# Column-block loads of the softmax stacks, and a lead of maxima built over five pairs

## The diff under test

Stacks and values are loaded in four blocks of 512 columns, with a semaphore for each block and head. From the third pair of a group on, each pair's plan has one "load" of one head's block of the next group (keys' high part twice by one broadcast DMA, keys' low part, three query parts; with the last head of a block its 512 rows of values). The first group's blocks are loaded at the start, block by block, the queries of blocks 0 and 1 on ScalarE's queue. TensorE waits for the block that it comes to. `RAMP` goes from 12 to 5. The diff:

```diff
--- before.py
+++ after.py
@@ -52,7 +52,7 @@
 TQ = QB // P
 TAKES = HG * TQ * NQ * (NQ + 1) // 2 + NQ
 LEAD = 74
-RAMP = 12
+RAMP = 5
 ORDER = ("takes", "add", "scores", "takes", "scores", "scores", "takes", "scores", "values0", "sums", "takes",
          "takes", "scores", "takes", "scores", "scores", "takes", "values1", "scores", "takes")
 
@@ -1015,6 +1015,8 @@
                 j, r = u // 2, u % 2
                 if q < NQ:
                     plan.append(("scores", q, i, j, r))
+                if u == 5 and 2 <= p < 2 + NQ * HG and not last:
+                    plan.append(("load", (p - 2) // HG, (p - 2) % HG))
                 if behind and r == 1:
                     if before[1] == 0 and (p > 1 or not first):
                         plan += {0: [("finish", ended), ("invert", ended, 0)], 1: [("invert", ended, 1)], 2: [("invert", ended, 2)]}.get(j, [])
@@ -1084,8 +1086,8 @@
         consts = sem("consts_loaded")
         masks_ready = sem("masks_ready")
         ones_ready = sem("ones_ready")
-        stack_loaded = [[sem(f"stack_loaded{b}{j}") for j in range(HG)] for b in range(2)]
-        v_loaded = [sem(f"v_loaded{b}") for b in range(2)]
+        stack_loaded = [[[sem(f"stack_loaded{b}{c}{j}") for j in range(HG)] for c in range(NQ)] for b in range(2)]
+        v_loaded = [[sem(f"v_loaded{b}{c}") for c in range(NQ)] for b in range(2)]
         max_done = sem("max_done")
         max_taken = sem("max_taken")
         neg_ready = sem("neg_ready")
@@ -1106,7 +1108,7 @@
         UNITS = PAIRS * HG * 2
         pair_at = {x: n for n, x in enumerate(pairs)}
         pair_at[(-1, 2 * NQ - 1)] = -1
-        STACK_LOADS = 6
+        STACK_LOADS = 5
         MASKS = 5
 
         def used(at, count):
@@ -1123,6 +1125,21 @@
             if isinstance(n, int) and n * count + at <= 0:
                 return
             eng.wait_ge(sem, (n * count + at) * per)
+
+        def load_k(eng, n, b, c, j):
+            rows, cols = bass.ds(n * P + j * D, D), slice(c * QB, (c + 1) * QB)
+            eng.dma_start(k_st[b][j][0:2 * D, cols].bitcast(F32),
+                          g.k_hi[rows, cols].unsqueeze(0).to_broadcast([2, D, QB])).then_inc(stack_loaded[b][c][j], 16)
+            eng.dma_start(k_st[b][j][2 * D:R, cols].bitcast(F32), g.k_lo[rows, cols]).then_inc(stack_loaded[b][c][j], 16)
+
+        def load_q(eng, n, b, c, j):
+            rows, cols = bass.ds(n * P + j * D, D), slice(c * QB, (c + 1) * QB)
+            for i, part in enumerate((g.q_hi, g.q_lo, g.q_hi)):
+                eng.dma_start(q_st[b][j][i * D:(i + 1) * D, cols].bitcast(F32), part[rows, cols]).then_inc(stack_loaded[b][c][j], 16)
+
+        def load_v(eng, n, b, c):
+            eng.dma_start(v[b][:, c * TQ:(c + 1) * TQ, :],
+                          g.v[c * QB:(c + 1) * QB, bass.ds(n * P, P)].rearrange("(t p) n -> p t n", p=P)).then_inc(v_loaded[b][c], 16)
 
         def run(eng, group):
 
@@ -1136,17 +1153,8 @@
 
             @block.sync
             def _(sp):
-                def load(n, b):
-                    for j in range(HG):
-                        rows = bass.ds(n * P + j * D, D)
-                        for i, part in enumerate((g.k_hi, g.k_hi, g.k_lo)):
-                            sp.dma_start(k_st[b][j][i * D:(i + 1) * D, :].bitcast(F32), part[rows, :]).then_inc(stack_loaded[b][j], 16)
-                        for i, part in enumerate((g.q_hi, g.q_lo, g.q_hi)):
-                            sp.dma_start(q_st[b][j][i * D:(i + 1) * D, :].bitcast(F32), part[rows, :]).then_inc(stack_loaded[b][j], 16)
-                    sp.dma_start(v[b][:], g.v[:, bass.ds(n * P, P)].rearrange("(t p) n -> p t n", p=P)).then_inc(v_loaded[b], 16)
 
                 def group(n, b, m, plan):
-                    last = isinstance(n, int) and n == G - 1
                     for item in plan:
                         if item[0] == "turn":
 
@@ -1158,18 +1166,24 @@
                                 sp.dma_start(stack[R:R + 1, cols].rearrange("o (t p) -> o t p", p=P).bitcast(F32),
                                              shift[j * TQ:(j + 1) * TQ, :].bitcast(F32)).then_inc(shift_loaded, 16)
                             reach(sp, shift_loaded, n, NQ, q + 1, 16 * HG)
-                            if isinstance(n, int) and n == 0 and q == 1:
-                                load(1, 1)
+                        elif item[0] == "load":
+                            _, c, j = item
+                            load_k(sp, n + 1, 1 - b, c, j)
+                            load_q(sp, n + 1, 1 - b, c, j)
+                            if j == HG - 1:
+                                load_v(sp, n + 1, 1 - b, c)
                         elif item[0] == "store":
                             q = item[1]
                             of = n if q >= 0 else n - 1
                             reach(sp, hT_ready, n, NQ, q + 1)
                             sp.dma_start(g.hT[bass.ds(of * P, P), q % NQ * QB:(q % NQ + 1) * QB], hT[q % 2][:]).then_inc(hT_stored[q % 2], 16)
-                            if q < 0 and not last:
-
-                                load(n + 1, 1 - b)
-
-                load(0, 0)
+
+                for c in range(NQ):
+                    for j in range(HG):
+                        load_k(sp, 0, 0, c, j)
+                        if c >= 2:
+                            load_q(sp, 0, 0, c, j)
+                    load_v(sp, 0, 0, c)
                 run(sp, group)
                 for b in range(2):
                     sp.wait_ge(hT_stored[b], 16 * G * NQ // 2)
@@ -1186,10 +1200,10 @@
                         if kind == "max":
                             _, q, j, t, p, _ = item
                             own = b if q < NQ else 1 - b
-                            if q % NQ == 0 and t == 0:
+                            if t == 0 and p == 0:
 
                                 uses = m + 1 if q < NQ or b == 0 else m + 2
-                                pe.wait_ge(stack_loaded[own][j], 16 * STACK_LOADS * uses)
+                                pe.wait_ge(stack_loaded[own][q % NQ][j], 16 * STACK_LOADS * uses)
                             tile = TQ * (q % NQ) + t
                             width = min(QB, P * (tile + 1) - p * QB)
                             ins = nc.tensor.matmul(bank[:, 0:width], q_st[own][j][0:R, tile * P:(tile + 1) * P],
@@ -1229,8 +1243,9 @@
                             if r == 0:
                                 if i == 0:
                                     reach(pe, sums_out, 2 * n, NQ, 2 * q - 1)
-                                    if q == 0:
-                                        pe.wait_ge(v_loaded[own], 16 * (m + 1))
+                                if i == 2 * (q % NQ):
+                                    uses = m + 1 if q >= 0 or b == 1 else m
+                                    pe.wait_ge(v_loaded[own][q % NQ], 16 * uses)
                             for j in range(HG):
                                 ins = nc.tensor.matmul(psO[j * D:(j + 1) * D, first:QB], v[own][:, 2 * i + r, j * D:(j + 1) * D],
                                                        probs[i % 2][j][:, r, first:QB], start=(i == 0 and r == 0),
@@ -1277,6 +1292,9 @@
 
                 for tile, name in ((ident, "c_ident"), (later, "c_later"), (laterT, "c_laterT")):
                     act.dma_start(tile[:], g.ins[name]).then_inc(consts, 16)
+                for c in range(2):
+                    for j in range(HG):
+                        load_q(act, 0, 0, c, j)
                 run(act, group)
 
             @block.gpsimd
```

## The computation

```python
q = (xn @ Wq.T).reshape(b, s, NUM_HEADS, HEAD_DIM)
k = (xn @ Wk.T).reshape(b, s, NUM_HEADS, HEAD_DIM)
v = (xn @ Wv.T).reshape(b, s, NUM_HEADS, HEAD_DIM)
attn = jnp.einsum('bqhd,bkhd->bhqk', q, k) * (1.0 / np.sqrt(HEAD_DIM))
attn = jnp.where(jnp.tril(jnp.ones((s, s), bool))[None, None], attn, -jnp.inf)
attn = jax.nn.softmax(attn, axis=-1)
h = jnp.einsum('bhqk,bkhd->bqhd', attn, v).reshape(b, s, hid)
```

## The kernel as it stood

| what | us |
|---|---|
| time, median of 3 | 2008.04 |
| the profiled execution's own time | 2011.94 |
| its span | 2010.3 |
| TensorE (PE) busy | 1777.4 (88%) |
| VectorE (DVE) busy | 1016.1 (51%) |
| ScalarE (ACT) busy | 752.9 (37%) |
| GpSimd (POOL) busy | 593.1 (30%) |
| first and last start of a "max" matmul | 473.4, 1078.7 |
| first and last start of a "scores" matmul | 500.9, 1134.6 |

### Its profile

One profiled execution on the slowest core, in us unless ns is written; L12 is line 12 of the kernel. 1 busy time (PEld: TensorE's weight loads), 2 busy tenths in 40 slices (PEclk: granted clock), 3 DMA queues, 4 the chain that ended last, 5 costly groups with the idle time before them and its releaser, 6 DMA issues. The chain is left out here.

```text
span 2010.3 us, 30237 instructions
## 1 busy us (share of the span) xinstructions
PE 1777.4 (88%) x10496; PEld 1272.7 (63%) x10497; DVE 1016.1 (51%) x1987; ACT 752.9 (37%) x1378; POOL 593.1 (30%) x528
## 2 busy tenths in 40 slices
PE   6999988994999979979999578699999999999960
PEld 5888877992544434444444266487877887878750
DVE  5666654223776766656674158514144144242428
ACT  3222224330255545545556433314144244142411
POOL 2422110002266646646667546100000000000015
PEclk9999998995599989989999889799999999999985
DMA  5222233547600060070000185504044144040128
GB/s 211 75 74 100 74 122 131 178 157 181 134 25 7 21 138 12 1 158 6 7 12 12 45 303 203 213 31 162 26 156 150 46 153 158 31 156 28 35 76 279
DMA packets 106708, 205.28 MB, mean 102 GB/s; under 512 B 11648, under 2 KB 45568, under 8 KB 103424
## 3 DMA queue, kind: packets, MB, share of 16 engines
q1 hardware_dynamic: 82640, 126.41, 20.9%
q0 software_dynamic: 17792, 67.11, 9.0%
q10 hardware_dynamic: 6192, 10.69, 1.4%
HBM read 135.89 MB, written 68.16 MB: 102 GB/s over the span
## 5 line engine op out<-in xcount | busy, mean ns | idle before, releaser
L1268 ACT ACTIVATE sa_probs<-sa_psS 128x512 f32<-128x512 f32 (+1 forms) x640 | 322.7, 558 | 337.0 <-PE sa_psS L1220 175.5
L1295 POOL TENSOR_TENSOR sa_pair_sum<-sa_probs 128x512 f32<-128x512 f32 (+1 forms) x320 | 369.3, 1169 | 258.3 <-ACT sa_probs L1268 256.9
L1329 DVE TENSOR_REDUCE sa_piece_max<-sa_psM 128x1 f32<-128x512 f32 (+3 forms) x640 | 354.3, 600 | 176.4 <-PE sa_psM L1195 109.8
L1195 PE MATMUL sa_psM<-sa_k_st,sa_q_st 96*128 96x512 f32 (+3 forms) x640 | 250.7, 442 | 30.0 <-DVE sa_maskT L1318 16.4
L1215 PE MATMUL sa_psS<-sa_q_st,sa_k_st 97*128 97x512 f32 (+1 forms) x640 | 247.9, 428 | 22.9 <-DMA sa_q_st<-sa_shift 20.9
L1215 PEld LDWEIGHTS sa_psS<-sa_q_st,sa_k_st 97*128 97x128 f32 x640 | 124.1, 198 | 112.2 <-ACT sa_probs L1268 70.7
L1195 PEld LDWEIGHTS sa_psM<-sa_k_st,sa_q_st 96*128 96x128 f32 x640 | 128.7, 212 | 103.3 <-issue 66.5
L2052 DVE TENSOR_TENSOR ex_inner<-ex_gate,ex_psU 128x512 f32<-128x512 f32 x72 | 49.3, 686 | 249.6 <-PE ex_psU L161 249.6
L1235 PE MATMUL sa_psO<-sa_probs,sa_v 128*32 128x512 f32 (+1 forms) x1280 | 158.6, 567 | 7.3 <-ACT sa_values L1275 6.7
L1897 POOL DMA_DIRECT2D raw_g<-L_ffn_WgT_in x7 | 5.3, 761 | 457.3 <-DVE ex_lo_g L2042 457.3
L2056 DVE TENSOR_TENSOR ex_innerT_lo<-ex_psT,ex_innerT_hi 128x512 fp32r<-128x512 f32 x72 | 46.3, 684 | 168.5 <-ACT ex_innerT_hi L1988 168.5
(11 more groups left out here) (254 smaller groups left out, 3457.9 us busy)
## 6 DMA issues: line engine op xcount, KB each, us to landing
raw_g<-L_ffn_WgT_in POOLq DMA_DIRECT2D x8, 2048.0 KB, 9.2
raw_u<-L_ffn_WuT_in POOLq DMA_DIRECT2D x8, 2048.0 KB, 9.9
raw_d<-L_ffn_WdT_in POOLq DMA_DIRECT2D x8, 2048.0 KB, 11.4
ex_x<-rows_dram SPq DMA_DIRECT2D x44, 256.0 KB, 2.7
outs_dram<-la_zeros SPq DMA_DIRECT2D x8, 1280.0 KB, 5.5
outs_dram<-ex_y ACTq DMA_DIRECT2D x36, 256.0 KB, 2.0
sa_k_st<-k_hi_dram SPq DMA_DIRECT2D x32, 256.0 KB, 10.6
sa_q_st<-q_hi_dram SPq DMA_DIRECT2D x32, 256.0 KB, 13.5
```

The source lines that it names most:

```text
L1195: ins = nc.tensor.matmul(bank[:, 0:width], q_st[own][j][0:R, tile * P:(tile + 1) * P], k_st[own][j][0:R, p * QB:p * QB + width], start=Tru ...
L1268: nc.scalar.activation(probs[i % 2][j][:, r, first:QB], psS[u % NB][:, first:QB], ACT.Exp, scale=SCALE).then_inc(probs_ready, 1)
L1295: nc.gpsimd.tensor_tensor(pair_sum[i % 2][j][:, first:QB], probs[i % 2][j][:, 0, first:QB], probs[i % 2][j][:, 1, first:QB], ALU.add).then ...
L1329: nc.vector.reduce_max(piece_max[:, j, t, p:p + 1], psM[at % TAKES % NB][:, 0:width], AX_X).then_inc(max_taken, 1)
```

## On the chip

The edit hardly moved the run time (+0.24%).

The changed kernel takes 2011.85 us (median of 20 runs, 2007.83 to 2016.66) against 2007.94 us for the kernel before (20 runs). The ratio is 1.0024, 95% interval 1.0017 to 1.0031: slower by some 4 to 5 us. The forecast was 1964 us.

A forecast was written before the change was run, and what follows sets the result against it. TensorE was taken to bound the softmax stage, idling for two named transfers. Waits 20, clock after them 7, start 9 and ramp 8 make 44 us off 2008.0: 1964 us, range 1946 to 1982.

The forecast's parts named there:

- The two later bursts: Shift rows behind whole-group loads on SyncE's queue: both TensorE waits of about 10 us should go, about 20 us gained.
- 3.5 us of half clock after each: After each of the two long waits, the clock stays low for some 7 us; removing this gains 7 us in all.
- The start: Block 0's maxima stop waiting for later heads' full stacks, as only a quarter of each loads first: about 9 us gained.
- The cost of the pieces: On SyncE's queue, at most a few 0.4 MB pieces stand before a shift row, about 2 us each at 207 GB/s.
- The forecast's strongest case for the other side: At sixteen block turns, shift rows delayed some 3 us each, clock falling: costs 48 us, near 2012; given little, slower 0.02.
- The shorter ramp: After the start, thinning VectorE's burst of maxima may let TensorE run denser and the clock rise earlier: 8 us gained.

## Looking back

### Why the prediction was wrong

**The main cause.** The first group's load became 60 DMAs on SyncE's queue instead of 25, and the first shift rows (the negated maxima of the first 512 queries, which the first scores need) are issued behind all of them. Sixteen of the DMAs are broadcasts whose outermost dimension is 2. Around them the DMA engines' busy share was 0.1 to 0.2, two or three of 16, at mostly 41 to 49 GB/s, and an issue of SyncE that else takes 0.42 us took up to 9.92. The shift rows were ready at 489.7 us and were issued at 518.1; TensorE waited 36.8 us, and the first score came at 527.2 instead of 500.9 us. Issuing only these four DMAs on another queue took the changed kernel from 2011.85 to 1981.82 us; replacing only the broadcasts by two plain DMAs each took it to 1989.12; both together gave 1972.05.

**The two later bursts: right.** The forecast took away two waits of about 10 us behind a whole-group load and 3.5 us of half clock after each, 27 us in all. The stores at the groups' ends show 13.2 us for each, 26.4, and after the first score TensorE never again waited for a shift row.

**The start: this step failed.** The forecast said that since only a quarter of each stack is loaded first, the maxima of the first 512 queries run sooner, about 9 us gained. They did run sooner: the shift rows were ready 7.3 us earlier than before. The step that failed is the one that was left out, from rows that are ready to rows that have landed. The forecast claimed at most a few pieces before a shift row, which holds for the loads spread over pairs, and not for the first fill: there the rows stood ready for 28.4 us before they were issued, and took some 5 us more than before from issue to first score. The term was +26.3 us instead of -9, 35 us of the 48 by which the forecast missed. A gain was possible: with both repairs the first score starts 15.1 us earlier than in the kernel before.

**The cost of the pieces: too low in the fill.** The forecast took pieces of 0.4 MB at the old burst's 207 GB/s. From 476 to 484 us the fill ran at 81 GB/s, and at 233 with two plain DMAs in place of each broadcast. It gave the broadcast no price.

**The rival's number: a coincidence.** The forecast's strongest case for the other side ended near 2012 us, and 2011.85 was measured. But it had each of sixteen shift rows delayed by 3 us, with the clock falling each time; the loss came once, at the first, and the clock stayed at full speed in the later groups. The agreement is luck.

**The shorter ramp: wrong sign.** It was put at 8 us gained through an earlier rise of the clock. The clock did leave half speed sooner, but from the first score to the first store the kernel took 68.4 us instead of 63.8. With the ramp alone put back, the kernel fell from 1.0024 to 0.9999 of the time before (0.9989 to 1.0009), about 4 to 5 us. Two things are seen: TensorE waited 3.1 us longer for the first shift rows, having fewer maxima to do in that time, and some 2 to 3 us more for VectorE, which was busy 9.47 us of 10 once the clock was up. The reading that at half clock a long burst of maxima hides behind an equally slow TensorE fits these rows; it was not tested by itself.

**The sum.** Bursts -26.4, first score +26.3, the rest of the first group +3.7: +3.6 us, against +3.9 between the medians. Against the forecast the start makes 35 us of the miss and the ramp some 12.

### What to carry to other kernels

When a load is cut into blocks, walk the issuing queue in program order and ask for every small transfer on the critical path what is issued ahead of it, in the prologue as well as in the steady state; rows that are ready early are worth nothing behind 60 issues. Before a DMA is merged into a broadcast to save an issue, look at its outermost dimension: here, to save one issue of 0.42 us, the first fill ran in stretches at 81 instead of 233 GB/s, though the same broadcasts spread over the later groups cost nothing measurable. A slower build-up of work on the second engine pays only if that engine is not the one that binds once the first runs at full clock, and it leaves the first engine less to do in an early wait.

### What the runs showed of the hardware

With the broadcasts in the first fill, issues of SyncE that else take 0.42 us took 2 to 9.92 us, while the DMA share was as low as 0.1 to 0.3. With each broadcast replaced by two plain DMAs the longest issue there took 1.6 us. At the same time ScalarE's queue stayed usable: four 2 KB rows issued there at 489.24 us came before a score that started at 497.3, with the other queue's fill still running. That is 8.1 us from issue to score, against 3.8 with hardly anything in flight. And 76 plain DMAs of one queue, free of broadcasts, still needed 39.5 us to issue. That the issuing and not the bandwidth set the end of this fill is read from the share, 1.07 from 476 to 484 us and then 0.63 and 0.50 in the two stretches of 8 us up to 500.
